# Edge gathers by 192-node spans that cross group borders, more early reset products, and a new order of the last stores

## The edit

The nodes are cut into 262 spans of 192 that ignore group borders, with one gather each; a span that lies across a border is used by two groups. Of three groups, two meet three spans and one meets four (64, 192, 192 and 64 of its columns), and each met span is a piece with a one-hot build and a product of its own. Gathers go into a ring of 12 places with a semaphore each. Of the first 40 groups, three in four now have the early reset product. The last four YT stores and the last HR stores are issued behind the last MT store, the YT ones also behind the AD store.

```diff
-FAST_COLS = ((0, 128), (128, 192), (320, 192))
-W = len(FAST_COLS)
-WT = W * NG
+SPAN = 192
+W = 3
+WINDOWS = -(-NP // SPAN)
+NW = -(-WINDOWS // W)
+WT = W * NW
+RING = 4 * J
 WIDE = 2 * P
-BACK = max(at % P for at, n in FAST_COLS)
+BACK = 64
 LATE = NG - 4
-GATED = (0, 2), (0, 1, 2, 3)
+GATED = (0, 1, 2), (0, 1, 2, 3)
...
-class Mode:
-    def __init__(self, cols, wide, spans, parts, landings):
-        self.cols = cols
-        self.wide, self.spans, self.parts = wide, spans, parts
-        self.landings = landings
-    def gathered(self, n, g):
-        per_group = 16 * self.landings
-        return g.dma(4, self.landings) + per_group * n * groups_of_slot(g.slot(4), 4)
-def tiles_of(at, n):
-    return range(at // P, -(-(at + n) // P))
-SLOW = Mode([(P * j, P) for j in range(J)], P, [(0, P)] * J, [[(j, 0)] for j in range(J)], 1)
-FAST = Mode(FAST_COLS, WIDE, [(at - P * tiles_of(at, n)[0], P * len(tiles_of(at, n))) for at, n in FAST_COLS],
-            [[(w, P * (j - tiles_of(at, n)[0])) for w, (at, n) in enumerate(FAST_COLS) if j in tiles_of(at, n)] for j in range(J)], W)
+class Piece:
+    def __init__(self, slot, sub, column, origin, at, n, room):
+        self.slot, self.sub, self.column = slot, sub, column
+        self.origin, self.at, self.n = origin, at, n
+        self.tiles = range(at // P, -(-(at + n) // P))
+        self.room, self.wide = room, P * len(self.tiles)
+        self.shift = P * self.tiles[0] - origin
+    def room_of_tile(self, j):
+        return self.room + P * (j - self.tiles[0])
+class Slow:
+    def pieces(self, g):
+        return [Piece(g.slot(4), j, g.index + j * NG, P * j, P * j, P, P * j) for j in range(J)]
+    def wait_rows(self, eng, landed, n, g):
+        wait(eng, landed[g.slot(4)], g.dma(4) + 16 * n * groups_of_slot(g.slot(4), 4))
+class Fast:
+    def pieces(self, g):
+        out = []
+        for v in windows_of(g.index):
+            origin = SPAN * v - GN * g.index
+            at, end = max(origin, 0), min(origin + SPAN, GN)
+            room = out[-1].room + out[-1].wide if out else 0
+            out.append(Piece(v % RING // J, v % J, v, origin, at, end - at, room))
+        return out
+    def wait_rows(self, eng, landed, n, g):
+        for v in windows_of(g.index):
+            if g.index == 0 or v not in windows_of(g.index - 1):
+                eng.wait_ge(landed[v % RING], 16 * (n * windows_of_slot(v % RING) + v // RING + 1))
+def windows_of(index):
+    return range(GN * index // SPAN, -(-GN * (index + 1) // SPAN))
+def last_group_of(v):
+    return min(SPAN * (v + 1) - 1, NP - 1) // GN
+def windows_of_slot(u):
+    return len(range(u, WINDOWS, RING))
+SLOW, FAST = Slow(), Fast()
...
-                if g := group_of(6):
-                    k = g.slot(4)
-                    wait(sp, n_trc, g.done())
-                    sp.dma_start(half_of_pair(YT, g), n_T[k]).then_inc(n_yst[k], 16)
+                g = group_of(6)
+                if g and not (g.fixed and g.index >= NG - 4):
+                    turned_store(g)
                 if g := group_of(9):
                     k = g.slot(8)
                     wait(sp, n_mc, g.done())
@@ -827,14 +869,21 @@
                     if not g.kept:
                         wait(sp, n_hk, g.done())
                         sp.dma_start(group_of_table(HN, g), n_h[g.slot(4)]).then_inc(h_st[g.slot(4)], 16)
-                    if g.gate_early() and not (g.fixed and g.index >= LATE):
+                    if g.gate_early() and not (g.fixed and g.index > LATE - 4):
                         gate_store(g)
+
+            def turned_store(g):
+                k = g.slot(4)
+                wait(sp, n_trc, g.done())
+                sp.dma_start(half_of_pair(YT, g), n_T[k]).then_inc(n_yst[k], 16)
 
             def gate_store(g):
                 wait(sp, gr_copied, NG + g.gate())
                 sp.dma_start(group_of_table(HR, g), n_gr[g.slot(4)]).then_inc(gr_moved[g.slot(4)], 16)
 
             run_pass(sp, norm, 9, unroll=8)
+            for index in range(LATE - 3, LATE):
+                gate_store(Group(index // 8, index % 8, unroll=8))
             sp.wait_ge(n_zz, NG)
...
+            for index in range(NG - 4, NG):
+                turned_store(Group(index // 8, index % 8, unroll=8))
...
-                    for index in range(NG):
-                        g = Group(index // U, index % U)
-                        k = g.slot(4)
-                        wait(pool, used_rows, g.freed(4))
-                        for w in range(W):
-                            at = w * NG + index
-                            nc.gpsimd.indirect_dma_start(gath[k][:, w, 0:width], None, rows,
-                                                         bass.IndirectOffsetOnAxis(ap=ROWI[:, at:at + 1], axis=0)).then_inc(landed[k], 16)
-                    for u in range(4):
-                        pool.wait_ge(landed[u], 16 * FAST.landings * (n + 1) * groups_of_slot(u, 4))
+                    for v in range(WINDOWS):
+                        if v >= RING and (v == RING or last_group_of(v - RING) > last_group_of(v - RING - 1)):
+                            pool.wait_ge(used_rows, last_group_of(v - RING) + 1)
+                        nc.gpsimd.indirect_dma_start(gath[v % RING // J][:, v % J, 0:width], None, rows,
+                                                     bass.IndirectOffsetOnAxis(ap=ROWI[:, v:v + 1], axis=0)).then_inc(landed[v % RING], 16)
+                    for u in range(RING):
+                        pool.wait_ge(landed[u], 16 * (n + 1) * windows_of_slot(u))
...
-                    for w, (at, n) in enumerate(mode.cols):
-                        last = nc.scalar.activation(c_sg[g.slot(2)][:, at:at + n], c_ad[k][:, at:at + n], ACT.Sigmoid,
-                                                    bias=gath[k][:, w, D:D + 1])
+                    for piece in mode.pieces(g):
+                        cols = slice(piece.at, piece.at + piece.n)
+                        last = nc.scalar.activation(c_sg[g.slot(2)][:, cols], c_ad[k][:, cols], ACT.Sigmoid,
+                                                    bias=gath[piece.slot][:, piece.sub, D:D + 1])
                     last.then_inc(c_sgs, 1)
...
-                    for w, (shift, n) in enumerate(mode.spans):
-                        last = nc.vector.tensor_scalar(onehot[g.slot(2)][:, w * mode.wide:w * mode.wide + n],
-                                                       iota_b[:, BACK - shift:BACK - shift + n],
-                                                       column(LOC, g, w), column(WD, g, w), ALU.is_equal, ALU.mult)
+                    for piece in mode.pieces(g):
+                        last = nc.vector.tensor_scalar(onehot[g.slot(2)][:, piece.room:piece.room + piece.wide],
+                                                       iota_b[:, BACK + piece.shift:BACK + piece.shift + piece.wide],
+                                                       column(LOC, piece), column(WD, piece), ALU.is_equal, ALU.mult)
                     last.then_inc(n_oh, 1)
...
                     wait(pe, n_oh, g.done())
-                    wait(pe, landed[g.slot(4)], mode.gathered(1, g))
-                    for j, parts in enumerate(mode.parts):
-                        for i, (w, at) in enumerate(parts):
-                            first = w * mode.wide + at
+                    mode.wait_rows(pe, landed, 1, g)
+                    for j in range(J):
+                        parts = [piece for piece in mode.pieces(g) if j in piece.tiles]
+                        for i, piece in enumerate(parts):
+                            first = piece.room_of_tile(j)
                             last = nc.tensor.matmul(bank[k][:, j * D:(j + 1) * D], onehot[k][:, first:first + P],
-                                                    gath[g.slot(4)][:, w, 0:D], start=(i == 0), stop=(i == len(parts) - 1))
+                                                    gath[piece.slot][:, piece.sub, 0:D], start=(i == 0), stop=(i == len(parts) - 1))
                     last.then_inc(n_agg, 1)
...
                     wait(pe, c_oh, g.done())
-                    wait(pe, landed[g.slot(4)], mode.gathered(2, g))
-                    for w, (at, n) in enumerate(mode.cols):
-                        last = nc.tensor.matmul(bank[k][:, at:at + n], gath[g.slot(4)][:, w, 0:D], onehot[k][:, at:at + n],
+                    mode.wait_rows(pe, landed, 2, g)
+                    for piece in mode.pieces(g):
+                        cols = slice(piece.at, piece.at + piece.n)
+                        last = nc.tensor.matmul(bank[k][:, cols], gath[piece.slot][:, piece.sub, 0:D], onehot[k][:, cols],
                                                 start=True, stop=True)
                     last.then_inc(c_agg, 1)
```

More of the change, by code:

```diff
@@ L484, in build_gnn @@
         t_b = early("t_b", [P, NT])
-        bound_r = early("bound_r", [P, W, NG])
+        bound_r = early("bound_r", [P, W, NW])
         bound_c = early("bound_c", [P, W])
@@ L488, in build_gnn @@
```

(67 more changed lines are left out.)

12 lines of the change are left out of this document (6 added, 6 removed).

## The program it belongs to

```python
# L0: gcn_conv twice, relu between
deg = segment_sum(ones(E), dst) + 1; dinv = rsqrt(deg)
h = x @ W; agg = segment_sum(h[src] * (dinv[src] * dinv[dst])[:, None], dst) + h * (dinv * dinv)[:, None] + b
x = layernorm(x + L0)
# L1
att = sigmoid(x[src] @ W_att[:d] + x[dst] @ W_att[d:] + b_att)
aggregated = segment_sum((x[src] @ W_msg + b_msg) * att, dst)
gi = aggregated @ W_ih.T + b_ih; gh = x @ W_hh.T + b_hh
r = sigmoid(i_r + h_r); z = sigmoid(i_z + h_z); n = tanh(i_n + r * h_n)
h_new = (1 - z) * n + z * x
L1 = gamma * (h_new - mean(h_new)) * rsqrt(var(h_new) + 1e-5) + beta
out = layernorm(x + L1)
```

## Where the time went without the edit

| | before |
|---|---|
| median of three runs | 1632.32 us (1630.06 to 1634.13) |
| the profiled execution | 1628.37 us, span 1626.5 us |
| PE, DVE busy | 1406.7 us (86%), 1363.6 us (84%) |
| ACT, POOL busy | 1207.8 us (74%), 1000.8 us (62%) |
| DMA | 487.64 MB, mean 300 GB/s |
| pass `conv`, first gather to last aggregation | 157.2 to about 590 us |
| pass `norm`, first gather to last gather | 603.1 to 971.8 us |
| pass `gru`, first gather to last aggregation | 999.6 to about 1447 us |

### One profiled run, no edit

The page is one execution under the profiler, slowest core; times in us unless marked ns, Lnnn a source line. Parts: engine busy times, 40 slices in busy tenths (PEclk is TensorE's granted clock), DMA queues, the critical chain, the costliest instruction groups (busy, mean ns, idle before and its releaser), DMA issues. The chain is left out here.

```text
span 1626.5 us, 30611 instructions
## 1 busy us (share of the span) xinstructions
PE 1406.7 (86%) x7563; PEld 944.8 (58%) x7563; DVE 1363.6 (84%) x4529; ACT 1207.8 (74%) x2959; POOL 1000.8 (62%) x1014
## 2 busy tenths in 40 slices
PE   5411999999999977889999997999999999987765
PEld 2200677777777765656666663555555555546554
DVE  7964798888888867887988883989999999988787
ACT  6874455555555545887888895988899999976877
POOL 5001777666666627777777773776777777725443
PEclk9855999999999987999999999999999999999998
DMA  8799899999999955999999998899997888849998
GB/s 306 298 381 362 273 345 354 345 310 284 286 285 286 287 196 183 349 366 345 374 333 338 328 328 298 257 292 293 292 288 223 231 227 224 229 134 344 391 394 330
DMA packets 234302, 487.64 MB, mean 300 GB/s; under 512 B 38168, under 2 KB 39890, under 8 KB 234144
## 3 DMA queue, kind: packets, MB, share of 16 engines
q1 hardware_dynamic: 202576, 416.46, 71.6%
q0 software_dynamic: 28688, 58.89, 16.0%
q10 hardware_dynamic: 2880, 10.49, 1.6%
HBM read 290.38 MB, written 195.31 MB: 299 GB/s over the span
## 5 line engine op out<-in xcount | busy, mean ns | idle before, releaser
L961 POOL DMA_INDIRECT gaths<-MT,ROWI x294 | 324.6, 1104 | 136.3 <-issue 96.1
L961 POOL DMA_INDIRECT gaths<-XP,ROWI x294 | 295.1, 1004 | 169.0 <-issue 67.0
L961 POOL DMA_INDIRECT gaths<-G,ROWI x294 | 280.3, 953 | 115.8 <-issue 88.7
L1065 ACT ACTIVATE room<-bank,b_sb 128x512 f32<-128x512 f32 x196 | 124.1, 684 | 173.4 <-PE bank L1736 173.4
L1744 PEld LDWEIGHTS bank<-w_sb,room 128*128 128x128 f32 x1568 | 190.3, 192 | 46.4 <-issue 46.4
L1744 PE MATMUL bank<-w_sb,room 128*128 128x128 f32 x1568 | 190.7, 275 | 0.0
L1736 PE MATMUL bank<-room,w_sb 128*128 128x512 f32 x392 | 184.2, 592 | 0.0
L1772 PE MATMUL bank<-gaths,onehots 128*128 128x128 f32 x980 | 139.2, 292 | 37.4 <-DMA gaths<-G,ROWI 31.0
L1772 PEld LDWEIGHTS bank<-gaths,onehots 128*128 128x128 f32 x980 | 124.3, 201 | 66.7 <-issue 50.2
L1094 ACT ACTIVATE room<-room,st_m,st_r 128x128 f32<-128x128 f32 x384 | 157.1, 482 | 0.0
L1882 PE MATMUL bank<-ident,room 128*128 128x128 f32 x784 | 109.0, 292 | 49.9 <-ACT room L1196 45.0
(11 more groups left out here) (240 smaller groups left out, 3180.9 us busy)
## 6 DMA issues: line engine op xcount, KB each, us to landing
MT<-room SPq DMA_DIRECT2D x98, 260.0 KB
room<-in_xT SPq DMA_DIRECT2D x98, 256.0 KB
room<-DQ SPq DMA_DIRECT2D x98, 256.0 KB
G<-room SPq DMA_DIRECT2D x98, 256.0 KB
OWN<-room SPq DMA_DIRECT2D x98, 256.0 KB
room<-OWN SPq DMA_DIRECT2D x98, 256.0 KB
YT<-room SPq DMA_DIRECT2D x98, 256.0 KB
room<-YT SPq DMA_DIRECT2D x98, 256.0 KB, 3.7
```

What stands on the lines that cost most here:

```text
L961: nc.gpsimd.indirect_dma_start(gath[k][:, w, 0:width], None, rows, bass.IndirectOffsetOnAxis(ap=ROWI[:, at:at + 1], axis=0)).then_inc(land ...
L1065: last = nc.scalar.activation(rows[k], bank[2 + 2 * k + h][:], ACT.Relu, bias=b1_sb[:, h:h + 1])
```

## Measured

New time over old: 1.0053, so slower.

The kernel takes 1639.55 us, the median of five runs (1635.07 to 1640.94), where the kernel before takes 1630.06 us beside it (1629.64 to 1634.13). The ratio is 1.0053 with a 95% interval of 1.0036 to 1.0071: slower by about 9 us, between 6 and 12. The forecast of 1629 us was on the wrong side.

The account below looks back on a forecast made before the run. Norm was taken as bound by GpSimd's gathers, then TensorE and DMA; conv by TensorE; late gru by ScalarE. Terms -6 - 7.7 + 4 + 1.5 + 3 + 2, about -3 us, gave 1629 us, range 1618 to 1640.

Parts of the forecast that it names:

- Norm, forecast as -6 us: Norm: 32 fewer gathers let GpSimd need 3.36 us a group instead of 3.77, so the pass loses 6 us.
- the nine new reset products: Norm: 9 more products at 0.86 us on TensorE, with 33 more products 15 us together, fit into its slack.
- The forecast named TensorE and the DMA engines: Norm: with fewer gathers the next limit is TensorE (98 of 100 us busy later) and DMA engines (share 1.00).
- Conv, forecast as +3 us: Conv: bound by TensorE, gains nothing from fewer gathers and pays 3 us for 33 extra pieces.
- The term of 0.1 us for a fourth piece: Conv: each of 33 extra pieces of 64 columns costs an estimated 0.1 us.
- Gru, forecast as -7.7 us for the products and +5.5 us for the pieces: Gru: 9 groups go from 5.16 to 4.31 us, minus 7.7; fourth pieces add 4 us late, 1.5 us early.
- the term of TensorE: Gru, first 40 groups: the fourth piece of every third group adds some 1.5 us on TensorE.
- The fourth sigmoid: Gru, last 58 groups, ScalarE always busy: a fourth sigmoid piece adds 0.2 us, 19 times, plus 4 us.
- The border, forecast as +2 us: Between norm and gru: gathers still wait for all YT stores, which now leave last, plus 2 us.
- The other side that the forecast named: Norm gains nothing and small pieces cost twice the estimate: 1641 us; chance of slower by over 0.3% 0.24.
- the case that the DMA engines hold norm: Norm: 9 more HR stores meet full DMA engines, so it gains nothing; part of the 1641 us alternative.

## Review

### Why the prediction was wrong

The forecast was 1629 us, a gain of 3 us by its sum; measured was 1639.55 us against 1630.06 us, slower by a factor of 1.0053 (1.0036 to 1.0071).

**The main cause of the slowdown.** Every third group now has four pieces where it had three, with the same 512 columns, and in conv and gru the engine that pays for the extra piece is the one that sets the pace. The kernel before with its gathers untouched and only such extra pieces in conv and gru took 1645.41 us against 1630.29 us, ratio 1.0102; conv went from 425.5 to 432.0 us and gru from 438.2 to 445.4 us. The spans without the rest of the change gave 431.7 and 444.9 us. The later stores add 3.6 us at the border of norm and gru: with only the last YT and HR stores put back to their old places, that border fell from 25.1 to 21.5 us and the kernel from 1639.55 to 1636.07 us. Against these two stand what the early products saved in gru, about 7 us, and what was left of the gain in norm, 2 us.

**Norm, forecast as -6 us: this step failed.** It was right that the gathers, one each 1.25 us without a break, set the pace of norm before, and that fewer of them help: the spans alone took norm from 370.2 to 361.4 us, 8.8 us. Nearly all of this gain lies in the first 40 groups: from the first aggregation to VectorE's sum for the 41st group norm took 160.2 us before and 152.0 with the spans alone, from there to the last group 213.3 and 212.7 us. In that later part TensorE is 98 to 100 of 100 us busy. It was wrong to count the nine new reset products as free because TensorE had 28 us to spare in the old profile. In the old kernel they were free (norm 370.3 us, whole kernel 1621.58 us, ratio 0.9944) and the gathers kept their pace, 368.7 us from the first to the last with and without them. On top of the spans, which had taken that pace away, the same nine products made norm 6.5 us longer, and norm fell by 2.0 us in all. Both gains were put into one sum, but having the one took most of the other away.

**Which engine holds norm then.** The forecast named TensorE and the DMA engines. For the last 57 groups TensorE is borne out by its busy time. For the first 40, where the nine products are, four kernels each left out a part of them. With their stores cut to an eighth norm was 365.7 us instead of 368.2, with the products cut to a quarter of their columns 367.6, with both 365.6, with the ScalarE copies cut too 365.0. So the products' time on TensorE gave back under 1 us of the 5.8 that was cut, and the bytes of the stores 2.5 us, in a stretch where the profile gives the 16 DMA engines a mean busy share of 1.02 to 1.03. The same pass differs by about 1 us from profile to profile. The 2.5 us stand clear of that: three kernels with small stores lie at 365.0 to 365.7 us and three with full ones at 367.6 to 368.2 us. The steps of 0.6 us don't. Of the 6.8 us between 361.4 and 368.2 us 3.6 remain without a cause that a run shows.

**Conv, forecast as +3 us: mis-sized.** It grew by 5.1 us, and by 6.2 with the spans alone. The term of 0.1 us for a fourth piece was too small: in the trace three pieces take 0.87 us and four take 1.04 us, 0.17 us more, and 1.10 us where the two of 64 columns follow each other. Two products of 64 columns take as long as 1.04 us less the two of 192 columns, 0.32 us each by the rate of 512 columns in 0.86 us: 0.20 us each, though by that rate their columns need 0.11. A product of 128 columns takes 0.22 us in the same trace (16 instructions, so eight products, from 407.08 to 408.86 us), so half the columns cost nearly as much. The Trainium skill says why such a price is to be looked for: "TensorE: Matmul & The Clock Gate", section "Back-to-back issue gap", has the spacing of products in a stream of weight loads and products set by both of them, and its section "LDWEIGHTS (loading the stationary operand)" gives a load of 128 columns 128 / 1.2 = 107 ns. By that, an estimate from the page, a product of two passes is held to about 0.21 us by its two loads; the trace's 0.20 us agrees.

**Gru, forecast as -7.7 us for the products and +5.5 us for the pieces.** The products came out as forecast: gru fell from 438.2 to 431.4 us with them alone, and from 444.9 to 437.4 us on top of the spans. The pieces cost 6.7 us with the spans alone, not 5.5. Again the term of TensorE was too small: up to the aggregation of the 41st group they cost 3.1 us (187.6 to 190.7), where 1.5 were forecast, and behind it 3.6 us, where 4 were. The fourth sigmoid was sized rightly at 0.2 us: 1.17 us for four against 0.98 for three. "ScalarE: Activation LUTs" of the Trainium skill, section "What ACT_TABLE_LOAD costs", gives an activation with a bias column 280 ns beside its elements and lets neighbours overlap by 93 ns; by these figures one more piece costs an estimated 187 ns; the trace's 0.19 us agrees. Together gru fell by 0.8 us, where 2.2 were forecast.

**The border, forecast as +2 us.** The mechanism was right, that the gathers wait for all YT stores and these now leave last: the first gather's wait ends at DMA YT<-room. The size was 3.9 us. In the trace the last YT store is out 3.7 us before the first gather.

**The other side that the forecast named.** It put 1641 us to the case that the DMA engines hold norm, so that it gains nothing, and that small pieces cost twice as much. The second half came true, with 0.17 to 0.20 us for 0.1. The first did so only in part: norm gained 2.0 us, and the bytes of the nine stores account for 2.5 us of what was lost. That the measured time lies near 1641 us is thus partly luck, as the 1.9 us more at the border and what no pass explains go the same way.

**What no pass explains.** The passes that the change touches add up to 6.2 us, the medians differ by 9.5. In the profiles the first gather starts 1.7 us later and the last pass is 2.3 us longer, but over all ten profiles, with that code the same or nearly so, the first gather lies between 157.2 and 162.1 us and the last pass between 160.0 and 164.8 us. The profile of the kernel before has the earliest start of all, and its execution was 1.7 us under the median. The start may be in part the change's own: the three kernels with the old setup tables start to gather at 157.2 to 158.9 us, the seven with those of the spans at 158.9 to 162.1. No run changed the tables alone, so whether a part of these 3.3 us belongs to the change is open.

### What to carry to other kernels

When a change relieves the engine that paces a stage and also gives new work to the others, price the new work in the kernel that the change will leave, not against the slack in the old profile: that slack may be there only because of the pace that the change takes away. Here the cheap half of the change, nine more early products in the old kernel, was worth 9 us alone and nothing on top of the spans (1635.78 us without them, 1636.07 with them).

Fewer and wider gathers that don't line up with the groups are bought with more and smaller instructions everywhere the rows are used. Count those first, on the engine that is 100% busy; a stage that is paced by something else gains nothing from fewer gathers and pays all the same. And before a store is moved behind another one, look for a later wait that names it.

### What was not expected of the hardware

In norm of the changed kernel, cutting 5.8 us of products out of an engine that is busy 56 of 60 us moved the pass by 0.6 us, and cutting about 2 MB of stores moved it by 2.5 us where the DMA engines move 370 GB/s (2 MB are 5.6 us at that rate). Here neither the busy share of TensorE nor a share above 1 on the DMA engines meant that all of the work taken away comes back. And a product of 64 columns, whose columns by the rate of a wide one need 0.11 us, took 0.20 to 0.23 us, nearly as long as one of 128.
